# Graph attention layer on one core: five of seven bins added as rounded part and rest, and the order of TensorE's passes

## The edit

The second layer takes five bins instead of six as rounded part and rest, and two instead of one in fp32. TensorE's adding of a step is parted in two functions. The fp32 passes now stand between the scores and the gather, and the fp32r passes behind the gather as before. VectorE's weighing waits in addition for the fp32 passes of two steps ago.

```diff
-    SPLIT, EARLY, WIDE, F32R = 6, 6, 3, mybir.dt.float32r
+    SPLIT, EARLY, WIDE, F32R = 5, 6, 3, mybir.dt.float32r
...
                     if t >= 2:
                         dve.wait_ge(s["low"], t - 1)
+                        dve.wait_ge(s["added_plain"], t - 1)
...
-                def add_up(t):
+                def add_plain(t):
                     b, g = divmod(t, PER)
                     pe.wait_ge(s["messages"], t + 1)
                     pe.wait_ge(s["weights"], t + 1)
...
                         if i == GX - 1:
                             pe.wait_ge(s["last_message"], t + 1)
                             pe.wait_ge(s["late_wide"], t + 1)
-                        nc.tensor.matmul(acc[:, b % 2, 0:CW], lane_wide[:, t % WIDE, i, :].bitcast(F32), msg[:, t % 2, i, :],
-                                         start=(g == 0 and i == SPLIT), stop=False, skip_group_check=True)
+                        ins = nc.tensor.matmul(acc[:, b % 2, 0:CW], lane_wide[:, t % WIDE, i, :].bitcast(F32), msg[:, t % 2, i, :],
+                                               start=(g == 0 and i == SPLIT), stop=False, skip_group_check=True)
+                    ins.then_inc(s["added_plain"], 1)
+
+                def add_pairs(t):
+                    b, g = divmod(t, PER)
                     pe.wait_ge(s["low"], t + 1)
                     for i in range(SPLIT):
...
                 for t in range(-AHEAD, R):
                     if t + AHEAD < R:
                         add_scores(t + AHEAD)
+                    if t >= 0:
+                        add_plain(t)
                     if 0 <= t + 2 < R:
                         gather(t + 2)
                     if t >= 0:
-                        add_up(t)
+                        add_pairs(t)
```

More of the change, by code:

```diff
@@ L1315, in layer1 @@
             "chain", "const", "hot", "scored", "absent", "first_read", "last_read", "first_lifted", "last_lifted", "top", "all", "negated", "exp", "lane_wide", "late_wide", "gathered",
-            "messages", "last_message", "weights", "high", "low", "added", "taken", "summed")}
+            "messages", "last_message", "weights", "high", "low", "added_plain", "added", "taken", "summed")}
         hot = sb("onehot", [P, RING + 2, GX, P], BF16)
```

## The computation

```python
H = jnp.matmul(x, W).reshape(n, HEADS, OUT_DIM).transpose(1, 0, 2)       # 4 heads of 32
s = H_s[:, src] + H_t[:, tgt]
s = jnp.where(s >= 0, s, ALPHA * s)
s = jnp.exp(s - jnp.max(s))
denom = jnp.zeros((HEADS, n), dtype=s.dtype).at[:, src].add(s)
alpha = s / (denom[:, src] + EPS)
H_sf = H[:, tgt]
agg = jnp.zeros((HEADS, n, OUT_DIM), dtype=H.dtype).at[:, src].add(alpha[..., None] * H_sf)
```

## Baseline

| what | value |
|---|---|
| time, median of 3 runs (lowest to highest) | 3213.75 us (3211.92 to 3215.92) |
| the profiled execution's own time | 3212.73 us |
| its span in the profile | 3210.9 us |
| busy over the span: PE, PEld, DVE, ACT, POOL | 91%, 83%, 95%, 79%, 16% |
| busy from 2500 to 2600 us, in the second layer: PE, DVE, ACT, POOL | 95.48, 99.25, 77.04, 31.91 us |
| granted TensorE clock in that stretch | 1.00 |
| the rest of six bins of 132 columns, DVE L1418, second layer (page, 343 times) | 1018 ns |
| the rest of five bins of 128 columns, DVE L966, first layer (page, 343 times) | 814 ns |

### Its profile

How to read it: one execution, slowest core, us unless ns; L and a number is a source line. 1 busy time by engine, 2 the same in 40 slices (tenths; PEclk the granted TensorE clock), 3 DMA queues, 4 the chain that set the end, 5 groups by cost and what they waited for, 6 DMA issues and landing times. The chain is left out here.

```text
span 3210.9 us, 102145 instructions
## 1 busy us (share of the span) xinstructions
PE 2929.2 (91%) x38700; PEld 2650.5 (83%) x38700; DVE 3045.6 (95%) x4683; ACT 2548.6 (79%) x6897; POOL 520.2 (16%) x741
## 2 busy tenths in 40 slices
PE   5777789999999999599999999988999999999996
PEld 4666677787778777499999999987999999999994
DVE  7999979999999998699999999988999999999997
ACT  5989878888888887488888888876777777777777
POOL 0000000000000000022222222221333333333331
PEclk9999999999999999599999999999999999999998
DMA  2000025555555556333333333324787888778872
GB/s 67 12 15 12 9 95 186 180 182 179 185 181 181 180 183 176 103 98 101 101 101 101 101 101 101 101 76 163 254 253 251 251 257 256 254 251 253 253 245 61
DMA packets 382826, 490.47 MB, mean 153 GB/s; under 512 B 69436, under 2 KB 318608, under 8 KB 382256
## 3 DMA queue, kind: packets, MB, share of 16 engines
q1 hardware_dynamic: 220388, 402.00, 40.8%
q10 hardware_dynamic: 161948, 81.89, 8.4%
HBM read 399.45 MB, written 84.33 MB: 151 GB/s over the span
## 5 line engine op out<-in xcount | busy, mean ns | idle before, releaser
L1042 POOL CAST l_lane_wide<-l_lane 128x512 fp32r<-128x512 bf16 x343 | 213.8, 623 | 1930.7 <-DVE l_lane L875 1335.8
L1059 PE MATMUL l_gathered<-xp,l_src_onehot 128*128 128x128 bf16 x7203 | 465.9, 221 | 16.7 <-DVE l_src_onehot L952 11.2
L1507 PE MATMUL l_gathered<-hp,l_onehot 128*128 128x128 bf16 x7203 | 458.5, 219 | 1.3 <-ACT e L1581 1.3
L722 PE MATMUL sc_z<-sc_onehot,pq 128*128 128x256 f32 (+1 forms) x2450 | 424.7, 295 | 24.8 <-DVE sc_leaky L632 20.1
L1059 PEld LDWEIGHTS l_gathered<-xp,l_src_onehot 128*128 128x128 bf16 x7203 | 406.9, 98 | 32.4 <-DVE l_src_onehot L952 11.7
L632 DVE SCALAR_TENSOR_TENSOR sc_leaky<-sc_z,sc_leaky 128x1024 f32<-128x1024 f32 (+3 forms) x325 | 370.8, 1141 | 59.7 <-ACT sc_leaky L806 52.1
L1507 PEld LDWEIGHTS l_gathered<-hp,l_onehot 128*128 128x128 bf16 x7203 | 406.2, 98 | 1.8 <-DVE e L1410 1.4
L726 PE MATMUL sc_z<-sc_onehot,pq 128*128 128x256 f32 (+1 forms) x2450 | 397.6, 284 | 0.0
L806 ACT ACTIVATE sc_leaky<-sc_z 128x1024 f32<-128x1024 f32 (+3 forms) x325 | 309.1, 951 | 107.8 <-PE sc_z L726 104.9
L1461 POOL CAST l_lane_wide<-l_lane 128x768 fp32r<-128x768 bf16 x343 | 288.6, 841 | 599.7 <-DVE l_onehot L1365 591.2
L1575 ACT CAST l_message_halves<-e 128x792 fp32r<-128x792 f32 x343 | 292.4, 853 | 108.5 <-DVE e L1410 90.4
(11 more groups left out here) (252 smaller groups left out, 6213.1 us busy)
## 6 DMA issues: line engine op xcount, KB each, us to landing
rows_got<-edge_rows_wide SPq DMA_DIRECT2D x338, 448.0 KB, 4.8
l_got<-edge_rows_src SPq DMA_DIRECT2D x343, 224.0 KB, 3.1
l_lane<-lane_rows SPq DMA_DIRECT2D x343, 224.0 KB, 4.5
lane_rows<-sc_lane_onehot ACTq DMA_DIRECT2D x168, 448.0 KB, 3.4
placed<-edge_rows SPq DMA_DIRECT2D x144, 512.0 KB, 3.7
out_dram<-X SPq DMA_DIRECT2D x12, 256.0 KB
S<-edge_rows_wide SPq DMA_DIRECT2D x5, 448.0 KB, 8.4
edge_rows<-e SPq DMA_DIRECT2D x98, 6.1 KB
```

The costliest lines, as they stand in the source:

```text
L722: nc.tensor.matmul(z[:, b, 0:nw, :], PQ[:, b0 + b, q, 0:C], hot[:, r % HOTS, b, 0, 0:nw, :], start=(b == u and q == 0), stop=False)
L1059: ins = nc.tensor.matmul(gps[:, t % 2, i * P:(i + 1) * P], hot[:, t % RING, i, :], parts[:, g * GX + i, q, :], start=(q == 0), stop=(q == 2))
L1507: ins = nc.tensor.matmul(gps[:, t % 2, i * P:(i + 1) * P], dst_hot[:, t % RING, i, :], hp[:, g * GX + i, q, 0:C], start=(q == 0), stop=(q ...
```

## Expected

The prediction took TensorE as the new limit, with a step of about 2.74 us and a block of 19.3 us; 49 blocks at +0.2 to +0.25 us gave +11 us, so 3223 us, range 3194 to 3239.

## Measured

The kernel now needs 0.65% more time.

| | before | after |
|---|---|---|
| time, median (lowest to highest) | 3212.84 us (3209.26 to 3215.92, 4 runs) | 3233.72 us (3231.14 to 3236.1, 4 runs) |
| span of the profiled execution | 3210.9 us | 3230.8 us |
| busy from 2500 to 2900 us: PE, DVE, ACT | 382.23, 397.39, 313.06 us | 396.00, 371.48, 290.01 us |
| granted TensorE clock in that stretch | 1.00 | 1.00 |
| time of one block of the second layer | 19.14 us | 19.56 us |

The change makes the kernel slower: the ratio of the times is 1.0065, with a 95% interval of 1.0048 to 1.0083, or 20.9 us.

A forecast was written before the change was run, and what follows sets the result against it.

The forecast's parts named there:

- VectorE sets the pace before, barely: Second layer before the change: VectorE busy 99% of the time, blocks of 19.05 us, TensorE waiting 0.85 us in each.
- The rest gets 0.14 to 0.18 us shorter: VectorE's rest, cut from 792 to 660 columns: 0.14 to 0.18 us off a step, 1.0 to 1.2 us off a block.
- A second bin in fp32 costs TensorE 0.07 to 0.09 us more than as a pair: TensorE's step: an fp32 bin holds it 0.19 us, a pair bin 0.118, so 0.07 to 0.09 us more.
- A second turn from fp32 to bf16 costs 0.10 us a step: TensorE's order: a gap from fp32 to bf16, none the other way, now met twice in a step, 0.10 us more.
- A block takes 19.3 us, with TensorE the limit: Second layer after: TensorE's step about 2.74 us, a block 19.2 plus 0.1 us for the excluding passes, VectorE waiting for the gather.
- The strongest way to the other side: No gap after the narrower fp32 passes: block 18.7 us, kernel near 3197 us; no chance of its own, faster overall 0.36.
- The new waits cost nothing, since the gather waits for the same: The change's added waits: no cost, because the gather already waits for the same messages.

## Afterwards

### Why the prediction was right, and which of its sizes were off

The main cause of the 20.9 us is that the change gave TensorE more to do than it had time for, and that its wait for VectorE did not vanish. A regular block took 19.19 us before and 19.65 us after (means from 2400 to 2950 us). At the end of a block TensorE's fp32r passes, here called the pairs, wait for VectorE's rest. Counted from start to start they began 1.22 us late in a block before, and 0.39 us late after. What is left of the block are TensorE's own passes: 17.97 us before, 19.26 after, as its ordinary step grew from 2.55 to 2.74 us. The work taken off VectorE, 0.85 us in a block, turned into waiting for the gather.

What tips it is the place of the fp32 passes ahead of the gather. That order alone, with the work of before, took 3231.04 us against 3210.75, 20.3 us of loss. With all passes of the changed kernel and only the fp32 ones moved on, ahead of the scores, so that a step has one stretch of fp32 passes and not two, the step was 2.63 us and the kernel took 3210.49 us, as before the change.

The predicted direction and the limit were right, with a chance of 0.52 given to slower. The forecast gave only about half of the loss.

**VectorE sets the pace before, barely.** Right. VectorE was busy 397.39 of 400 us. Just how barely, the prediction did not use: two bf16 passes more in a step, 0.11 us, made the kernel before 17.6 us slower, though TensorE's records show a wait of 0.85 us in every block.

**The rest gets 0.14 to 0.18 us shorter.** Right: 1016 to 851 ns, 0.165 us. What VectorE was busy with in a block fell from 19.02 to 18.17 us.

**A second bin in fp32 costs TensorE 0.07 to 0.09 us more than as a pair.** Slightly low. With two fp32 bins in the order of before, the step was 2.66 us against 2.55, 0.11 us more. The single fp32 bin took 0.19 us from its start to that of the pairs, which the prediction took as its price, but the bare pace is 0.11 us for each of its two passes, 0.22 for a bin. The Trainium skill, in "FP8 and Floating Point Precision", section "TensorE Precision Notes", says that true fp32 is four passes through the array. The trace agrees: a bin of 132 columns takes 0.22 us, in two recorded matmuls, and a bf16 pass of 128 columns 0.055 us (21 of them in 1.15 us), a fourth of that.

**A second turn from fp32 to bf16 costs 0.10 us a step.** Right in size, wrong in place. With one fp32 bin the step was 2.63 us where its passes stood ahead of the gather and 2.53 where they stood ahead of the scores; with two bins it was 2.74 and 2.63. But the gap is not behind the pairs. The prediction compared the start of the sixth weight load (2606.49) with that of the first bf16 matmul (2606.74). The sixth matmul itself starts at 2606.61 in the kernel before:

```profile
2606.61 0.29 PE L1527 MATMUL l_acc<-l_message_halves,l_lane_wide 128*128 128x264 f32 x1
2606.74 0.18 PE L1494 MATMUL l_scores<-hp,l_onehot 128*128 128x12 bf16 x1
```

That is 0.13 us, the pace of the pair passes (0.12) and hardly more. The extra lies at the other turn, from bf16 to fp32, of which the prediction said that it has no gap: in the changed kernel the second fp32 pass starts 0.20 us behind the first (2604.80 to 2605.00), and all later ones follow at 0.11. Each stretch of fp32 or fp32r passes has one turn of either kind, so the count of turns, and with it the sum, came out the same. That the size held in spite of the place is luck.

In time, the order of before, put back with two fp32 bins, saved 14.3 us, and the fp32 passes ahead of the scores saved 23.2 us.

**A block takes 19.3 us, with TensorE the limit.** The limit was right, and 19.3 us is close to the 19.26 us that TensorE's own passes need. The step of the prediction that failed is that it let TensorE never wait once it was the limit. In the changed kernel the pairs start 0.39 us late in a block, and with VectorE's rest cut from five bins to four, when the kernel took 3218.3 us, still 0.12 us late. The prediction said nothing of that wait. In the kernel before, VectorE's ordinary step takes 2.42 us (its weighings start at 2606.24 and 2608.66), seven of them 16.9 of the 19.02 us that it is busy in a block. So it has about 2 us of additional work in a block, around the block's end, and cannot use the time that it gained before, as it then stands waiting for the gather, 26.1 us in 400. A smaller miss is the block of before: the prediction divided 400 us by 21 and had 19.05 us, where a regular block takes 19.19.

**The strongest way to the other side: no gap, a block of 18.7 us, 3197 us.** Where the second turn was in fact taken away the kernel took 3210.49 us, with a regular block of 19.23 us. TensorE's passes needed 18.59 us of it, and 0.64 us was the same unforeseen wait for the rest. Even without the gap no gain over the kernel before was measured.

**The new waits cost nothing, since the gather waits for the same.** As far as the trace tells: in the changed kernel VectorE's waits are put down to the gather (26.1 us), none to the fp32 passes. In the order of before, with two fp32 bins, the same wait does show: 21.0 us in 400 went to the fp32 passes. How much of that lengthened the kernel was not tried.

The forecast of 3223 us stood 11 us below the measured time, inside the range up to 3239 us. As a sum over a regular block: 19.19 us before, 0.07 more that TensorE's passes need beyond it, 0.39 of waiting left, 19.65 us. The prediction had 0.25 us more than before in all, none of it as waiting, where 0.46 was measured.

The experiments do not part cleanly the cost of the second stretch of fp32 passes and that of the place. With one fp32 bin, the passes ahead of the scores made the kernel 11.5 us slower than before although the ordinary step was no longer and had one such stretch; ahead of the gather it was 20.3 us. The former is put down here to the later start of the gather after a block's end (1.57 against 1.21 us behind the pairs). That was read from the traces, and not tried by itself.

### What to carry to other kernels

When two engines hand work to each other with two buffers, and one has a burst of work now and then, neither the busier engine's work nor its sum with the other's slack gives the time: look for the instruction of the busy engine that starts closest behind the other's result (here a weighing at 2611.08 us, 0.07 us behind the end of its gather), since a longer step of the other engine reaches the time from there. The two rows are:

```profile
2609.68 1.33 PE L1507 MATMUL l_gathered<-hp,l_onehot 128*128 128x128 bf16 x21
2611.08 0.95 DVE L1410 TENSOR_TENSOR e<-l_gathered,l_weight 128x768 f32<-128x768 f32 x1
```

Before moving passes between places in TensorE's order, count the separate stretches of fp32 passes in a step, and keep the fp32 passes together. Read a wait of TensorE from start to start: its records showed 0.22 us where 0.40 were lost. The Trainium skill, in "Perfetto Trace Analysis", section "Identifying the Most-Contended Engine", advises to work first on the engine with the highest occupancy; VectorE at 99% was that engine here, with TensorE's matmuls at 96% right behind it. The relief of 0.85 us in a block was bought with TensorE's time, and in none of the three orders was the kernel faster than before. It was worth something only where the fp32 passes stood ahead of the scores: there the kernel with two fp32 bins took 3210.49 us (ratio to before 1.0003), and with one 3220.92 (1.0038).

### What the runs showed of the hardware

A stretch of fp32 or fp32r passes between bf16 ones costs TensorE 0.08 to 0.11 us beyond its passes, at a granted clock of 1.00: the step was 2.74 us with two stretches and 2.66 or 2.63 with one, and 2.63 against 2.55 or 2.53 with one fp32 bin. The records show the extra at the entry: the first of the four fp32 passes behind bf16 ones takes 0.20 us up to the next (2604.80 to 2605.00), the others 0.11. Behind fp32r passes all four take 0.11 (0.45 us together). The way back costs nothing visible: the first bf16 pass starts 0.11 us behind the last fp32 one.

The weight loads of the kernel after, fp32r and then bf16, from 2500 to 2900 us:

```profile
L1532 PEld LDWEIGHTS l_acc<-l_message_halves,l_lane_wide 128*128 128x128 f32 x715 | 95.1, 189 | 7.3 <-DVE l_message_halves L1419 7.3
L1508 PEld LDWEIGHTS l_gathered<-hp,l_onehot 128*128 128x128 bf16 x2986 | 178.7, 98 | 2.1
```

By the Trainium skill, "TensorE: Matmul & The Clock Gate", section "Weight-path perf modes — Fast Weight Load (FWL) and DoubleRow", the fast load is on for 128 weights of a type other than fp32. The trace agrees in that the bf16 loads took 98 ns and those of 4-byte values 189, a ratio of 1.9. Whether the extra at the entry belongs to that, no run here shows.
